# A Trainium2 kernel in which tokens sorted by expert come from DRAM rows and transposes in place of permutation products

### What is the reference?

```python
x = x + _L0_xattn_ref(_layernorm(x), ctx_4096, x1_scale, x1_zp, x2_scale, x2_zp)   # fake-quantised product
x = x + _L0_ffn_ref(_layernorm(x), w1, s1, w2, s2, w3, s3)                         # 4-bit SwiGLU
x = x + _L1_xattn_ref(_layernorm(x), ctx_4096, mask, q_w, k_w, v_w, o_w, q_norm_w, k_norm_w)
x = x + _L1_ffn_ref(_layernorm(x), gate_w, gate_b, expert_w, expert_b)             # top-1 of 8 experts

def _L1_ffn_ref(x, gate_w, gate_b, expert_w, expert_b):
    xf = x.reshape(-1, 512)
    gates = softmax(xf @ gate_w.T + gate_b)
    selected = argmax(gates, axis=-1)
    out = zeros
    for j in range(8):
        yj = xf @ expert_w[j].T + expert_b[j]
        out = out + where((selected == j)[:, None], yj, 0.0)
    return out
```

### What was edited?

The scratch tensor in DRAM gets rows of twice the length: the residual row of a token and its normalised row side by side. SyncE stores both. After the sorted places are known, four indirect gathers bring these double rows in sorted order, and only then the four gathers of bias rows are issued. TensorE turns the sorted normalised rows with 16 float32 transposes (four for each tile, ahead of the first expert step), ScalarE rounds the result to the float16 high part and VectorE makes the low part from the same bank. The 32 permutation products, and the high and low parts of the unsorted normalised tokens, are gone. The permutation matrix is now used only for the 16 small products, and is compared from a float16 row of numbers. The names are written ahead of the counts. Filler products (24, 16 and 40 of 128 columns, into a bank that nothing reads then) stand between the steps on TensorE.

```diff
--- before.py
+++ after.py
@@ -136,19 +136,19 @@
 
         we_hi = at(24, EXPERTS * ITEM, F16)
         we_lo = at(56, EXPERTS * ITEM, F16)
-        xn_hi = at(104, T * D, F16).rearrange("p (t d) -> p t d", t=T)
-        xn_lo = at(108, T * D, F16).rearrange("p (t d) -> p t d", t=T)
         sort_c = at(120, SC_COLS, F32)
         xs_hi = at(124, C * 512, F16).rearrange("p (c n) -> p c n", c=C)
         xs_lo = at(128, C * 512, F16).rearrange("p (c n) -> p c n", c=C)
-        ys = at(132, T * D, F32)
+        rows_s = at(132, T * 2 * D, F32)
+        xn_s = rows_s.rearrange("p (t k d) -> p t k d", t=T, k=2)[:, :, 1, :]
         bias_s = at(164, T * D, F32)
         perm = at(188, T * 512, F16).rearrange("p (t n) -> p t n", t=T)
         before = at(197, P, BF16)
+        iota_h = at(192, 512, F16)
         names = at(163, T * 2, F16).rearrange("p (t k) -> p t k", t=T)
         row_of = at(198, T, I32)
         expert_of = at(199, T, I32)
-        x_rows = nc.dram_tensor("x_rows", [B * S, D], F32).ap()
+        x_rows = nc.dram_tensor("x_rows", [B * S, 2 * D], F32).ap()
 
         def sb(name, shape, dtype):
             return ctx.enter_context(nc.sbuf_tensor(name, shape, dtype))
@@ -286,12 +286,9 @@
         logits = sem("logits")
         chosen = sem("chosen")
         sort_loaded = sem("sort_loaded")
-        xn_hi_cut = sem("xn_hi_cut")
-        xn_lo_cut = sem("xn_lo_cut")
         counted = sem("counted")
         perm_ready = sem("perm_ready")
-        sort_hi = sem("sort_hi")
-        sort_lo = sem("sort_lo")
+        xs_turned = sem("xs_turned")
         xs_hi_ready = sem("xs_hi_ready")
         xs_lo_ready = sem("xs_lo_ready")
         steps_ready = sem("steps_ready")
@@ -414,7 +411,8 @@
 
             for t in range(T):
                 sp.wait_ge(xn_ready, 2 * T + t + 1)
-                sp.dma_start(x_rows[t * P:(t + 1) * P, :], x_res[:, t, :]).then_inc(x_stored, 16)
+                sp.dma_start(x_rows[t * P:(t + 1) * P, 0:D], x_res[:, t, :]).then_inc(x_stored, 16)
+                sp.dma_start(x_rows[t * P:(t + 1) * P, D:2 * D], xn[:, t, :]).then_inc(x_stored, 16)
 
 
         @block.gpsimd
@@ -487,32 +485,26 @@
                     p_lo_part(8 * g + u, u)
 
 
-            for t in range(T):
-                pool.wait_ge(xn_hi_cut, t + 1)
-                if t == 2:
-                    pool.wait_ge(xn_ready, 3 * T)
-                if t == 3:
-                    pool.wait_ge(chosen, 1)
-                nc.gpsimd.tensor_tensor(xn_lo[:, t, :], xn[:, t, :], xn_hi[:, t, :], ALU.subtract).then_inc(
-                    xn_lo_cut, 1)
             pool.wait_ge(o_out, T)
-            pool.wait_ge(x_stored, 16 * T)
+            pool.wait_ge(x_stored, 32 * T)
+            pool.wait_ge(index_ready, 1)
+            for i in range(T):
+                nc.gpsimd.indirect_dma_start(rows_s[:, 2 * i * D:2 * (i + 1) * D], None, x_rows,
+                                             bass.IndirectOffsetOnAxis(row_of[:, i:i + 1], 0)).then_inc(x_sorted[i], 16)
             pool.wait_ge(index_ready, 2)
             for i in range(T):
-                nc.gpsimd.indirect_dma_start(ys[:, i * D:(i + 1) * D], None, x_rows,
-                                             bass.IndirectOffsetOnAxis(row_of[:, i:i + 1], 0)).then_inc(x_sorted[i], 16)
                 nc.gpsimd.indirect_dma_start(bias_s[:, i * D:(i + 1) * D], None, bias_in,
                                              bass.IndirectOffsetOnAxis(expert_of[:, i:i + 1], 0)).then_inc(
                                                  bias_sorted[i], 16)
             for i in range(T):
-                rows = slice(i * D, (i + 1) * D)
+                ys = rows_s[:, 2 * i * D:(2 * i + 1) * D]
                 pool.wait_ge(x_sorted[i], 16)
                 pool.wait_ge(bias_sorted[i], 16)
-                nc.gpsimd.tensor_tensor(ys[:, rows], ys[:, rows], bias_s[:, rows], ALU.add).then_inc(ys_ready, 1)
+                nc.gpsimd.tensor_tensor(ys, ys, bias_s[:, i * D:(i + 1) * D], ALU.add).then_inc(ys_ready, 1)
             for i in range(T):
                 pool.wait_ge(e_added, EXPERTS + i)
                 nc.gpsimd.indirect_dma_start(out, bass.IndirectOffsetOnAxis(row_of[:, i:i + 1], 0),
-                                             ys[:, i * D:(i + 1) * D], None).then_inc(out_stored, 16)
+                                             rows_s[:, 2 * i * D:(2 * i + 1) * D], None).then_inc(out_stored, 16)
             pool.wait_ge(out_stored, 16 * T)
 
 
@@ -781,24 +773,18 @@
                 o_cut(2 * m + 1, 1)
             e_cut(EXPERTS - 2, ITEMS - 2, 0)
             e_cut(EXPERTS - 1, ITEMS - 1, 1)
-            def xn_hi_part(t):
-                act.wait_ge(xn_ready, 2 * T + t + 1)
-                nc.scalar.activation(xn_hi[:, t, :], xn[:, t, :], ACT.Copy).then_inc(xn_hi_cut, 1)
-
             layer_norm_std(3, 0, 1)
             layer_norm_std(3, 1, 2)
             for t in range(T):
                 if t in (1, 3):
                     layer_norm_std(3, (t + 3) // 2, (t + 5) // 2)
                 turned_x(3, [t])
-                if t < 3:
-                    xn_hi_part(t)
-            xn_hi_part(3)
-
-
-            for c in range(C):
-                act.wait_ge(sort_hi, c + 1)
-                nc.scalar.activation(xs_hi[:, c, :], bank[4 + c][:], ACT.Copy).then_inc(xs_hi_ready, 1)
+
+
+            for i in range(T):
+                act.wait_ge(xs_turned, i + 1)
+                nc.scalar.activation(xs_hi[:, :, i * P:(i + 1) * P], chunks(bank[4 + i][:]), ACT.Copy).then_inc(
+                    xs_hi_ready, 1)
 
 
         @block.vector
@@ -1208,6 +1194,7 @@
 
             dve.wait_ge(sort_loaded, 16)
             nc.vector.tensor_copy(before, sort_c[:, SC_BEFORE:SC_BEFORE + P])
+            nc.vector.tensor_copy(iota_h, sort_c[:, SC_IOTA:SC_IOTA + 512])
             residual(3, o_out, bank[0:4], 1.0 / (W_SCALE * O_SCALE))
 
 
@@ -1234,15 +1221,15 @@
                                     over(first[:].unsqueeze(2), [P, T, EXPERTS + 1]), ALU.is_gt).then_inc(chosen, 1)
 
 
+            nc.vector.tensor_copy(names[:, :, 0], sort_c[:, SC_PLACE:SC_PLACE + T])
+            nc.vector.tensor_copy(names[:, :, 1], first[:]).then_inc(named, 1)
             dve.wait_ge(counted, 1)
             counts = bank[1][:, 0:T * EXPERTS].rearrange("p (t e) -> p t e", t=T)
             then(nc.vector.tensor_tensor(cand[:], onehot[:], counts, ALU.mult))
             nc.vector.tensor_copy(starts, bank[1][:, T * EXPERTS:T * EXPERTS + EXPERTS + 1])
             then(nc.vector.tensor_reduce(place, cand[:], AX.X, ALU.add))
-            nc.vector.tensor_copy(names[:, :, 0], sort_c[:, SC_PLACE:SC_PLACE + T])
-            nc.vector.tensor_copy(names[:, :, 1], first[:]).then_inc(named, 1)
             for t in range(T):
-                nc.vector.tensor_scalar(perm[:, t, :], iota, place[:, t:t + 1], None, ALU.is_equal).then_inc(
+                nc.vector.tensor_scalar(perm[:, t, :], iota_h, place[:, t:t + 1], None, ALU.is_equal).then_inc(
                     perm_ready, 1)
             dve.wait_ge(indexed, 1)
             of = bank[3][:, 0:2 * T].rearrange("p (t k) -> p t k", t=T)
@@ -1279,15 +1266,16 @@
             then(nc.vector.tensor_reduce(step_mask, cm, AX.X, ALU.add))
             then(nc.vector.tensor_scalar(step_mask, step_mask, 1.0 / W_SCALE, None, ALU.mult))
 
-            for c in range(C):
-                dve.wait_ge(sort_lo, c + 1)
-                nc.vector.tensor_copy(xs_lo[:, c, :], bank[c][:]).then_inc(xs_lo_ready, 1)
+            for i in range(T):
+                dve.wait_ge(xs_hi_ready, i + 1)
+                nc.vector.tensor_tensor(xs_lo[:, :, i * P:(i + 1) * P], chunks(bank[4 + i][:]),
+                                        xs_hi[:, :, i * P:(i + 1) * P], ALU.subtract).then_inc(xs_lo_ready, 1)
 
 
             dve.wait_ge(steps_ready, 1)
             for n in range(STEPS):
                 e = step_expert(n, mybir.EngineType.DVE)
-                rows = ys[:, bass.ds((n - e) * D, D)]
+                rows = rows_s[:, bass.ds((n - e) * (2 * D), D)]
                 dve.wait_ge(ys_ready, min(n + 1, T))
                 dve.wait_ge(e_unit, n + 1)
                 wait(dve, e_added, n)
@@ -1600,6 +1588,12 @@
                        for c in range(C)]).then_inc(logits, 1)
 
 
+            def keep_warm(count):
+                for _ in range(count):
+                    nc.tensor.matmul(bank[2][:, 0:P], ones_b[:], ones_b[:], start=True, stop=True,
+                                     skip_group_check=True)
+
+            keep_warm(24)
             pe.wait_ge(chosen, 1)
             for t in range(T):
                 terms = [(ones_b[:], choice_b[:, i, :]) for i in range(t)] + [(before, choice_b[:, t, :])]
@@ -1613,34 +1607,31 @@
             mm.then_inc(counted, 1)
 
 
-            for part, done, where in ((xn_hi, sort_hi, 4), (xn_lo, sort_lo, 0)):
+            keep_warm(16)
+            pe.wait_ge(named, 1)
+            for t in range(T):
```

(35 more changed lines are left out.)

### What does the profiler show before the change?

How to read it: one execution, slowest core, us unless ns; L and a number is a source line. 1 busy time by engine, 2 the same in 40 slices (tenths; PEclk the granted TensorE clock), 3 DMA queues, 4 the chain that set the end, 5 groups by cost and what they waited for, 6 DMA issues and landing times.

```text
span 631.6 us, 11348 instructions
## 1 busy us (share of the span) xinstructions
PE 593.0 (94%) x2978; PEld 281.8 (45%) x2978; DVE 449.1 (71%) x1075; ACT 404.7 (64%) x1107; POOL 276.1 (44%) x218
## 2 busy tenths in 40 slices
PE   9999999999998999998899999999998999996896
PEld 7545444444443444443344444444444444444342
DVE  5889876566677787887788888888887554557422
ACT  4868245555563678788999999999997444443100
POOL 0490014344410355556877777777776000002532
PEclk9999999999999999999999999999999999999799
DMA  7922103344420288986999998989898755531301
GB/s 260 409 104 67 67 1 144 106 166 166 166 77 24 51 221 179 227 181 119 190 182 185 167 173 164 176 167 170 171 170 171 283 201 205 204 129 67 107 28 67
DMA packets 180547, 96.56 MB, mean 153 GB/s; under 512 B 170528, under 2 KB 170656, under 8 KB 176672
## 3 DMA queue, kind: packets, MB, share of 16 engines
q1 hardware_dynamic: 178976, 91.95, 57.5%
q0 software_dynamic: 960, 3.15, 1.6%
q10 hardware_dynamic: 576, 1.05, 0.4%
HBM read 52.08 MB, written 2.10 MB: 86 GB/s over the span
## 4 chain that ended last, share of the span: by engine, by line
POOL 27%; issue 27%; PE 26%; DVE 11%; ACT 3%; DMA 3%; POOLq 1%; SPq 0%; ACTq 0%; DVEq 0%
PE bank L1305 23%; POOL arena L482 21%; POOL arena L472 5%; PE bank L1625 2%; DMA arena<-in_ffn_scale 2%; DMA arena<-in_stream 1%; DVE ln_st L821 1%; ACT bank L547 1%; POOL arena L447 1%; DVE arena L969 1%; DVE arena L849 1%; DVE arena L857 1%; DVE arena L827 1%; DVE arena L1003 1%; PE bank L1323 1%
## 5 line engine op out<-in xcount | busy, mean ns | idle before, releaser
L1305 PE MATMUL bank<-arena 128*128 128x512 f16 (+1 forms) x2448 | 545.0, 379 | 22.9 <-DVE arena L1143 12.8
L1305 PEld LDWEIGHTS bank<-arena 128*128 128x128 f16 (+1 forms) x2448 | 235.3, 98 | 311.3 <-issue 33.4
L482 POOL TENSOR_TENSOR arena<-arena 128x512 f16<-128x512 f32 x128 | 148.4, 1160 | 46.1 <-ACT arena L744 45.2
L749 ACT ACTIVATE arena<-arena,lift 128x512 f32<-128x512 f32 x128 | 91.9, 718 | 14.2 <-DVE lift L1165 10.0
L817 DVE SCALAR_TENSOR_TENSOR arena<-arena 128x512 f16<-128x512 f32 (+1 forms) x104 | 72.4, 749 | 34.6 <-ACT arena L527 34.6
L1162 DVE CUSTOM_DVE_ANT_0 arena<-bank,arena 128x512 f32<-128x512 f32 x128 | 87.6, 684 | 4.8 <-POOL arena L482 4.5
L527 ACT ACTIVATE arena<-arena 128x512 f16<-128x512 f32 (+1 forms) x104 | 57.7, 616 | 40.5 <-PE bank L1305 33.3
L744 ACT ACTIVATE arena<-arena 128x512 f16<-128x512 f32 x128 | 78.5, 614 | 0.0
L472 POOL TENSOR_TENSOR arena<-arena 128x512 f16<-128x512 f32 x32 | 45.1, 1409 | 66.7 <-DVE arena L1081 66.7
L547 ACT ACTIVATE bank<-bank 128x128 f32<-128x128 f32 x192 | 50.4, 263 | 25.3 <-PE bank L1305 25.1
L496 POOL TENSOR_TENSOR arena<-arena 128x512 f16<-128x512 f32 x4 | 4.6, 1160 | 93.9 <-ACT arena L786 88.9
(11 more groups left out here) (143 smaller groups left out, 472.9 us busy)
## 6 DMA issues: line engine op xcount, KB each, us to landing
arena<-in_stream SPq DMA_DIRECT2D x28, 1024.0 KB, 4.9
arena<-in_ffn_scale SPq DMA_DIRECT2D x11, 768.0 KB, 4.8
arena<-in_ffn_int SPq DMA_DIRECT2D x11, 512.0 KB, 3.3
arena<-arena SPq DMA_TRANSPOSE x160, 3.3
arena<-in_nat SPq DMA_DIRECT2D x2, 1024.0 KB, 9.9
arena<-in_stream SPq DMA_DIRECT2D x4, 256.0 KB, 5.9
arena<-in_stream ACTq DMA_DIRECT2D x4, 256.0 KB, 5.8
arena<-in_x SPq DMA_DIRECT2D x1, 1024.0 KB, 8.5
```

The lines of the kernel that those rows point to most:

```text
L482: nc.gpsimd.tensor_tensor(p_nat[u][:, S2:2 * S2], xn[:, (u + 2) % 4, :], p_nat[u][:, 0:S2], ALU.subtract).then_inc(p_lo, 1)
L749: nc.scalar.activation(xn[:, (u + 2) % 4, :], xn[:, (u + 2) % 4, :], ACT.Exp, bias=lift[:, u % 4:u % 4 + 1], scale=-1.0, accum_out=psum_p[ ...
L1305: mm = nc.tensor.matmul(out_ap, w, m, start=start and n == 0, stop=stop and n == 3 * len(pairs) - 1, skip_group_check=True)
```

### How long did it take before?

| | before |
|---|---|
| median of 3 runs | 632.76 us (631.48 to 632.85) |
| the profiled execution: its own time | 633.45 us |
| the profiled execution: span in the trace | 631.6 us |
| PE busy | 593.0 us (94%) |
| DVE busy | 449.1 us (71%) |
| ACT busy | 404.7 us (64%) |
| POOL busy | 276.1 us (44%) |
| chain that ended last, by engine | POOL 27%, issue 27%, PE 26%, DVE 11% |

### What was expected?

The prediction took TensorE to set the end, with the expert start waiting for the fourth gather. Its sum was 632.8 + 0.5 (later start) + 1.4 (clock), about 634.7 us, range 631.0 to 638.2.

### Faster or slower?

New time over old: 1.0097, so slower.

| | before | changed |
|---|---|---|
| median of four runs | 632.51 us | 638.80 us (637.12 to 639.11) |
| ratio, 95% interval | | 1.0097 [1.0075, 1.0119] |
| the profiled execution: its own time | 633.45 us | 639.06 us |
| its span in the trace | 631.6 us | 637.3 us |

The kernel became about 1% slower: 6.3 us by the medians, 5.7 us between the two spans. In a later comparison the unaltered changed kernel ran beside the kernel before once more: 638.31 us beside 634.36, and the ratio was 1.0071 [1.0046, 1.0096].

What follows compares the result with a forecast made beforehand.

Steps and rivals of the forecast that it cites:

- the path that sets the time: Last sublayer, sorting to experts: DMA path of four gathers, then transposes, sets the expert start, forecast near 598.2 us, 0.5 later.
- The fourth gather sets the start: Before the experts: TensorE takes all 16 transposes first, so the expert start waits for the fourth gather, landing near 597.5.
- First gather issued 1.6 us earlier than before: Gather issue after sorting: without the first four permutation products it moves from 589.9 to 588.3, about 1.6 us earlier.
- Four issues in a row take 3.9 us: Gather issues without bias gathers between them: 1.28 us each, so the fourth issues at about 592.2 after the first at 588.3.
- The fourth gather lands 5.3 us after its issue: DMA queue of double rows: 2 MB at about 310 GB/s take 6.8 us; issued about 592.2, the last lands near 597.5.
- Its transposes take 0.67 us: TensorE after the last landing: four transposes take 0.67 us, so the experts start near 598.2.
- These three terms: Path to the experts: first gather's issue 1.6 us earlier, last landing near 597.5, and four transposes of 0.67 us.
- 1.4 us for the clock once the experts run: Expert products: starting at clock 0.50 for 5.6 us and more loses about 3 us; half of it, 1.4, was added.
- The way to a faster kernel: Gathers to experts: full overlap, last landing 595.8, clock 1.00, experts at 596.3, kernel 631.3 us; chance of faster 0.23.

### Why the direction was right and the size was not

The prediction was 634.7 us, 1.9 above before, with 638.2 as its upper bound. The measured median was 638.8, 6.3 above before; in a second comparison it was 638.3 beside 634.4, a ratio of 1.0071. The direction and the path that sets the time were named rightly, the size was outside the range.

The main cause: TensorE has all 16 transposes ahead of the first expert product, so the experts wait for the fourth gather of double rows, where the kernel before used the same time for permutation products. Counted from the first layer-norm statistics of the last sublayer, the experts began at 28.7 us before and at 31.4 us in both traces of the changed kernel. With the permutation products put back in place of the transposes and the 40 fillers ahead of them, and all gathers, stores and other fillers kept, they began at 26.6 us and the kernel took 632.4 us, 0.998 [0.9966, 0.9994] of before. With the clock held up by fillers, moving two of the four groups of transposes between the steps, so that the first step needs two gathers only, started the experts 3.8 us earlier and took the ratio from 1.0050 to 1.0007.

Point by point, in times from the statistics (the prediction's own, less 569.0):

- The fourth gather sets the start: right, as the chain of waits shows.
- First gather issued 1.6 us earlier than before, at 19.3, since the four permutation products ahead of the index products are gone: wrong in size. It was issued at 19.9 and 20.2, 1.0 and 0.7 earlier than before. The index products need all four comparisons that build the permutation matrix. In the kernel before, the fourth had ended only 0.6 us before the index products began (587.42 and 588.04), so the products that went had hidden the comparisons and could not give back 1.6. The comparison from float16 did give time back (0.29 us a row tile instead of 0.42). The 24 fillers (products that nothing reads) ahead of the counting products took some of it again: they still ran when the choice of experts was ready, and the first counting product came 0.46 and 0.7 us after it in the two traces, where before that step took 0.06.
- Four issues in a row take 3.9 us: right, 4.0.
- The fourth gather lands 5.3 us after its issue: wrong, 6.1 and 6.3. The first landed after 4.6, near the 4.5 that the prediction's terms give (3.6 for 256 KB and 0.9 for the other half). What was too short was the queue behind it. The last three landed within 5.5 and 5.8 us of the first; for their 1.5 MB that is an estimate of 270 to 290 GB/s, where the prediction counted on 310. With the bias gathers held back the fourth still took 5.8, and with them on the queue one kernel's longest was 5.6, so their share is not shown, and why the queue moved more slowly stays open.
- Its transposes take 0.67 us: wrong, 1.12, because the clock was at 0.50. With more fillers ahead, at 1.00, they took 0.66.
- These three terms were 0.6 to 0.9, 0.8 to 1.0 and 0.45 us too small, and the start came 2.7 us later than before, where 0.5 was forecast. This is the step of the prediction that failed.
- 1.4 us for the clock once the experts run: near what was measured, but by luck. It was half of a loss of about 3 us that was to follow if the experts started at 0.50 and stayed there for 5.6 us. They did start at 0.50 in both traces, but stayed there only some 2 to 2.5 us (the clock of the 2 us stretches in which it rose was 0.93 and 0.83), and ran 29.6 to 29.8 us instead of 28.7, 1.0 to 1.15 longer. A loss nearly three times too large, halved for the chance that it does not come, gave 1.4 for a loss that did come. With fillers that held the clock they ran 28.5.
- The way to a faster kernel, gathers that overlap fully and land at 595.8, did not occur: the fourth landed at 599.0 in the earlier of the two traces. With the transposes between the steps and the clock held, the kernel only drew level, at 1.0007 [0.9994, 1.002].

The later start and the longer experts account for 3.7 to 3.9 us, of which the clock, in the last transposes and the experts, is 1.4 to 1.6. A further 1.8 us of the first pair of traces lay ahead of the changed stage: the clock fell to 0.50 near 202 us, in layer-norm work that is the same in both kernels. Without it the traced run would have taken about 637.3 us, inside the range. The second trace of the changed kernel has no such fall, a span of 635.1 us, 3.5 above before, and a time of 636.9. No forecast from the changed rows could hold that part. In the second comparison the kernel before itself went from 631.8 us at a mean granted clock of 0.992 to 635.8 us at 0.985; where its clock falls was not traced.

### What carries over to other kernels?

When work on a full engine is traded for a DMA, compare the chain, not the busy time: 10 us of products left TensorE here, but four issues, a landing of 6 us and a group of transposes took their place, one behind the other. Ask for each consumer how many transfers it really needs, and put it behind those alone; that order was worth 2 to 3 us here. Fillers that hold the clock are to be sized by the time the next real operand is ready; too many ahead of a short step delay it, here by 0.4 to 0.7 us. And before a step is counted as time won, look for what it had hidden: here the comparisons.

### What did the runs show of the hardware?

- An indirect gather of 128 rows occupied GpSimd for a pitch of 1.25 us (0.95 and a gap of 0.30; the first of a row 1.19 and 0.30), whether its rows were of 2 or 4 KB; twice the bytes were paid at the landing. The 256 KB gathers of the kernel before landed 3.5 to 3.7 us after their issue. Of four gathers of 512 KB the first landed after 4.6 us (590.66 to 595.2), the fourth after 6.1 to 6.3.
- From 594 to 602 us of the changed kernel the DMA share was 0.88 to 0.94 and 266 to 350 GB/s moved. The page "DMA: Bandwidth & Descriptors" of the Trainium skill, section "Anatomy of one DMA — SWDGE (gpsimd) path", prices one such DMA at about 2.0 us and its bytes at 436 GB/s. For 512 KB that makes an estimate of 3.2 us; the measured 4.6 for the first, with others behind it, is longer, and the measurement decides.
- The clock fell and rose around the gathers: after 3.5 us of idle TensorE it was at 0.50, the lower of its two levels (1.2 GHz), and in the kernel with the transposes between the steps and no fillers added the 12 products of the first step took 3.98 us instead of 2.59 while it changed back. The page "TensorE: Matmul & The Clock Gate" of the Trainium skill, section "What's actually happening", tells of these two levels, idle and busy; the traces agree. With 100 fillers in that stretch instead of 40, and more between the transposes, the clock stayed at 1.00 from 588 us on through the same landings.
- The permutation products, put back behind the fillers of 24 and 16 products, ran at the full clock, 6.94 us for 32, where before, starting at 0.50, they had taken 1.87 + 8.18 us. No run took those fillers away alone, so that they held the clock up there is likely and not shown.
